# 108 passes of a constant weight on TensorE between a convolution stage and an MLP

**Trace summary.** One profiled execution on the slowest core, in us unless ns is written; L12 is line 12 of the kernel. 1 busy time (PEld: TensorE's weight loads), 2 busy tenths in 40 slices (PEclk: granted clock), 3 DMA queues, 4 the chain that ended last, 5 costly groups with the idle time before them and its releaser, 6 DMA issues.

```text
span 1078.6 us, 21092 instructions
## 1 busy us (share of the span) xinstructions
PE 990.8 (92%) x5574; PEld 717.7 (67%) x5574; DVE 825.5 (77%) x1768; ACT 830.8 (77%) x1724; POOL 411.7 (38%) x353
## 2 busy tenths in 40 slices
PE   3999999999999467999999999999999849999996
PEld 2788888888888355666666666666666427767774
DVE  7777777777777565888888888888887667888885
ACT  2688888888887357898988888888888607787874
POOL 2666676666666153332333333333332001111110
PEclk9999999999999766999999999999999978999999
DMA  8777777777772592555555555555543247999995
GB/s 162 147 183 182 181 179 184 187 187 179 180 179 66 131 225 82 157 175 163 172 162 171 172 162 170 162 171 162 167 136 90 80 110 187 245 248 243 247 244 154
DMA packets 146312, 182.95 MB, mean 170 GB/s; under 512 B 13799, under 2 KB 140424, under 8 KB 143208
## 3 DMA queue, kind: packets, MB, share of 16 engines
q1 hardware_dynamic: 145480, 179.97, 62.5%
q10 hardware_dynamic: 800, 2.61, 1.0%
HBM read 124.28 MB, written 58.25 MB: 169 GB/s over the span
## 4 chain that ended last, share of the span: by engine, by line
PE 71%; DVE 12%; ACT 6%; issue 6%; DMA 3%; DVEq 1%; POOL 0%; ACTq 0%; SPq 0%; POOLq 0%
PE psum L573 22%; PE psum L653 21%; PE psum L643 6%; PE psum L644 6%; PE psum L645 6%; PE psum L552 6%; PE psum L600 3%; DVE arena_r L894 3%; ACT arena L706 2%; ACT arena_r L691 2%; DVE arena L919 1%; DMA arena<-lines_a 1%; DVE arena L923 1%; DVE arena L1079 1%; DVE arena L1068 1%
## 5 line engine op out<-in xcount | busy, mean ns | idle before, releaser
L573 PE MATMUL psum<-arena_r 112*128 112x464 f32 x1536 | 375.2, 386 | 0.3 <-issue 0.2
L573 PEld LDWEIGHTS psum<-arena_r 112*128 112x128 f32 x1536 | 276.8, 190 | 33.9 <-issue 1.1
L653 PE MATMUL psum<-arena,w2s 128*96 128x448 f32 x672 | 266.8, 542 | 2.8 <-DVE w2s L994 2.8
L787 ACT ACTIVATE arena<-psum,b1g 128x448 f32<-128x448 f32 x336 | 201.8, 630 | 58.3 <-PE psum L645 58.2
L497 POOL TENSOR_TENSOR arena_r<-arena,arena_r 96x448 fp32r<-96x448 f32 x112 | 134.1, 1197 | 268.7 <-DVE arena_r L969 194.8
L653 PEld LDWEIGHTS psum<-arena,w2s 128*96 128x96 f32 x672 | 109.8, 164 | 119.1 <-issue 111.8
L643 PE MATMUL psum<-arena_r,w1h 96*128 96x448 f32 x336 | 154.1, 459 | 14.2 <-POOL arena_r L497 13.0
L706 ACT ACTIVATE arena<-psum,bias_a 64x224 f32<-64x224 f32 (+1 forms) x288 | 117.0, 442 | 61.8 <-PE psum L573 50.6
L894 DVE TENSOR_TENSOR arena_r<-psum,arena_r 112x224 fp32r<-112x224 f32 x384 | 127.2, 382 | 48.3 <-ACT arena_r L691 47.5
L691 ACT ACTIVATE arena_r<-psum 112x224 fp32r<-112x224 f32 x384 | 112.6, 355 | 54.8 <-PE psum L552 52.5
L486 POOL TENSOR_TENSOR arena<-arena 128x448 f32<-128x448 f32 x96 | 110.0, 1146 | 109.8 <-DVE arena L923 109.2
(11 more groups left out here) (94 smaller groups left out, 1146.1 us busy)
## 6 DMA issues: line engine op xcount, KB each, us to landing
arena<-lines_a SPq DMA_DIRECT2D x48, 448.0 KB
arena<-in_x_dram SPq DMA_DIRECT2D x48, 392.0 KB
y_scratch<-arena SPq DMA_DIRECT2D x48, 392.0 KB
arena<-in_x_dram SPq DMA_DIRECT2D x112, 168.0 KB, 2.5
z_scratch<-arena SPq DMA_DIRECT2D x112, 168.0 KB, 2.0
arena<-z_scratch SPq DMA_DIRECT2D x48, 392.0 KB
out_dram<-arena SPq DMA_DIRECT2D x48, 392.0 KB
arena_r<-y_scratch SPq DMA_DIRECT2D x98, 168.0 KB, 2.6
```

The costliest lines, as they stand in the source:

```text
L573: mm = nc.tensor.matmul(p_conv[s % 2][:, 0:NCOL], w[:, p, s, TW * k:TW * k + TW], v[:, p, s, slot0 + k:slot0 + k + JP, :].rearrange("p j i ...
L653: mm = nc.tensor.matmul(p_o[k][0:C, 0:CH], w2s[:, p, m, :], hid[:, p, m, CH * t:CH * t + CH], start=(m == 0), stop=(m == MT - 1))
L787: nc.scalar.activation(hid[:, p, m, CH * t:CH * t + CH], p_h[m][:, 0:CH], ACT.Gelu, bias=b1g[:, m:m + 1]).then_inc(gelu_done, 1)
```

**Old kernel.**

| | before |
|---|---|
| median of three runs | 1080.11 us |
| profiled execution, its own time | 1080.37 us |
| its span | 1078.6 us |
| TensorE busy | 990.8 us (92%) |
| ScalarE busy | 830.8 us (77%) |
| VectorE busy | 825.5 us (77%) |
| GpSimd busy | 411.7 us (38%) |

**Computes.**

```python
y = conv_general_dilated(x, dw_w, padding=((3, 3), (3, 3)), feature_group_count=96) + dw_b   # 7 x 7
y = transpose(y, (0, 2, 3, 1))
mu, var = mean(y, -1), mean(square(y - mu), -1)
y = (y - mu) * rsqrt(var + 1e-6) * ln_w + ln_b
y = gelu(einsum('bhwc,cd->bhwd', y, w1) + b1)            # 96 -> 384
gx = sqrt(sum(square(y), axis=(1, 2)))                   # over the pixels of an image
y = gamma * (y * gx / (mean(gx, -1) + 1e-6)) + beta + y
x = x + transpose(einsum('bhwd,dc->bhwc', y, w2) + b2, (0, 3, 1, 2))   # 384 -> 96
out = conv_general_dilated(round_to_fixed(x), power_of_2(weight), padding=((1, 1), (1, 1)),
                           feature_group_count=96) + bq  # 3 x 3
```

**Change tried.** TensorE's program gets a helper that issues matmuls of 96 x 128 weights (the first 128 columns of `w1h`) with all 384 columns of `w1h`, into PSUM bank 7, which nobody reads. It runs 50 of them before the transposes of the statistics and 58 after them. The third number of `WARM` is not used.

```diff
+WARM = (50, 58, 25)
...
         def _(pe):
             pe.wait_ge(consts, 2)
 
+            def keep_warm(passes, to=7):
+
+                for _ in range(passes):
+                    nc.tensor.matmul(bank[to][:, 0:HID], w1h[:, 0:128], w1h[:, :], start=True, stop=True)
+
...
             conv_stage(stages["a"], KA, 0, ((toep_h, xt_h), (toep_h, xt_l), (toep_l, xt_h)), bias_products)
 
 
+            keep_warm(WARM[0])
             pe.wait_ge(stages["a"]["out"], C)
             pe.wait_ge(stat_in, 1)
             for g in range(G):
...
             mm.then_inc(stat_t, 1)
+            keep_warm(WARM[1])
 
             def up(i, p, t):
```

**After the run.** Run time stayed within half a per cent, down by 0.2%.

| | before | after |
|---|---|---|
| median us | 1080.88 (1079.95 to 1082.32, 12 runs) | 1078.82 (1077.33 to 1080.54, 12 runs) |
| profiled execution, its own time | 1080.37 us | 1077.63 us |
| its span | 1078.6 us | 1075.8 us |
| TensorE busy | 990.8 us | 1007.2 us |

The ratio after to before is 0.998, with a 95% interval of 0.9971 to 0.9989: the changed kernel is faster by 2.1 us, and the interval reaches from 1.2 to 3.1 us. TensorE works 16.4 us more, and the kernel is shorter.

What follows compares the result with a forecast made beforehand. Where the change acts, the path was taken to run through VectorE, the transposes, the statistics' store and their broadcast, not TensorE. The terms summed as 1.0 - 2.1, or -1.1 us, to 1079.0 us, range 1076.3 to 1082.3.

Steps and rivals of the forecast that it cites:

- the cost set against it, 1.0 us: At the broadcast of the statistics: a start about 1 us late, entered as 1.0 us in the sum.
- TensorE's clock is low when the added passes begin: Before the transposes of the statistics: clock already fallen to 0.50, or 1.2 GHz; the first stage's last eight transposes take 0.64 us.
- The clock needs about 9 us of work to rise: In the first block: about 25 passes slow (8 us), 25 fast (4.5 us), so the transposes start 3.4 us late.
- Most of that delay is hidden by the store of the statistics, but the broadcast starts 1.0 us late: Behind the transposes: 3.4 us late, but the store needs 2 to 2.5 us, not 4.53; broadcast about 1 us late.
- 13 slow passes are worth 0.16 us each, 2.1 us: In image 0 after 389.56 us: 13 passes that ran at 1.2 GHz each take about 0.16 us less, gaining 2.1 us.
- ScalarE hands the gain on to the sum without a gap: From 394.45 us to the sum at 414.34 us: ScalarE has no real gap, so the 2.1 us reach the second image.
- The gap ahead of the second image, and the slow clock behind it, stay: Ahead of the second image: TensorE's 4.92 us gap, with the slow clock behind it, remains.
- The 58 passes last 10.4 us, up to the first MLP pass: Behind the transposes of the statistics: 58 passes at full clock take 10.4 us, about up to the first MLP pass.

**Why the prediction was right or wrong.**

The main cause of the measured outcome: the passes behind the transposes keep TensorE at 2.4 GHz (or, where they stand alone, bring it there) until the MLP starts. The first tiles of image 0 (448 pixels each) then run at full clock, ScalarE no longer waits 0.49 us ahead of each Gelu there, and the sum over the pixels of image 0, which the second image's work needs, comes earlier. From the second tile to that sum the kernel before took 24.78 us, the changed one 22.42 us. With only the 58 passes added, those behind the transposes of the statistics, it was again 22.42 us, and the kernel took 1078.24 against 1080.07 us (ratio 0.9985, 0.9974 to 0.9995); with only the 50 ahead of those transposes it was 25.57 us, and no gain was measured (1080.08 us, ratio 1.0003, 0.9992 to 1.0014).

The prediction said 1079.0 us and 1.1 us of gain; measured were 1078.82 us and 2.1 us (ratio 0.998, interval 0.9971 to 0.9989, or 1.2 to 3.1 us). The direction and the path of the gain were right, the gain was put at half its size, because the cost set against it, 1.0 us, didn't come. That 1079.0 lies so near to 1078.82 us is in part luck: the prediction started from 1080.11 us for the kernel before, the median of three runs, and twelve runs gave 1080.88 us. Point by point:

- *TensorE's clock is low when the added passes begin.* Right: the granted clock is 0.50 in that stretch, and the last eight transposes of the stage take 0.68 us.
- *The clock needs about 9 us of work to rise.* Wrong, and this is the step that made the first block too long. It was taken from the rise in image 0, where the clock went up at 394.5 us after work from 385.3 us on with a hole of 0.55 us in it. Under the 50 passes it rose after 4.2 us, in a second trace of the same kernel after 6.2 us, in that of the 50 alone after 4.2 us, and under the 58 passes alone after 4.5 us. Where image 0 again began at 1.2 GHz, it rose 9.0 us (store held back, no pass added) and 11.4 us (50 passes alone) after the first MLP pass, each time with a hole of 0.5 to 0.7 us in the work. Whether the hole makes the difference isn't shown: behind the sum, in work without a hole, the rise came anywhere from 4.2 to 7.4 us. The Trainium skill, in "TensorE: Matmul & The Clock Gate", Part 1: The HAM clock gate, puts the rise around 4 us into sustained matmul activity and calls it run-variable; three of the four rises under the added passes agree with it, and the 6.2 us of the other don't fit the half microsecond of spread that the same passage gives. So the 50 passes took 10.8 and 11.8 us instead of 12.5, and the transposes came 1.75 and 2.70 us late, counted from the start of the first stage's last transposes, instead of 3.4.
- *Most of that delay is hidden by the store of the statistics, but the broadcast starts 1.0 us late.* The hiding is right, the size is the term that failed: counted from the first stage's last transposes, the broadcast started 0.1 us earlier than before in the one trace and 0.4 us later in the other, and the second tile of image 0 came 0.02 us later and 0.02 us earlier. The store took 4.53 us in the kernel before, started while the DMA engines were still busy (share 0.93 from 374 to 376 us, 0.78 to 377 us); in the changed one it was issued 1.5 and 2.5 us later and took 2.92 and 2.46 us, which gives back 1.6 and 2.1 us. Had the transposes come 3.4 us late as predicted, a store of 2.46 us would by the same sum have left an estimated 1.3 us. So it was the 9 us for the clock that failed, more than the price of the store. With the store held back 2.6 us by four VectorE operations and no pass added, it took 2.47 us, the second tile came 0.17 us later, and the kernel took 1080.72 against 1080.07 us (ratio 1.0009, 0.9998 to 1.002). The Trainium skill, in "DMA: Bandwidth & Descriptors", Anatomy of one DMA, gives a fit for a DMA issued from GpSimd, about 2.0 us and the bytes at 436 GB/s; for the 196 KB of this store the estimate from it is 2.5 us. The 2.47 us agree with it, though this store comes from ScalarE's queue, while the 2.92 us of the changed kernel lie 0.4 us above it; against the 2.47 us, the 4.53 us of the kernel before contain 2.1 more.
- *13 slow passes are worth 0.16 us each, 2.1 us.* Nearly right: 2.36 and 2.41 us from the second tile to the sum. Of that, 0.60 us fall ahead of the second tile's first Gelu (1.53 us after its first pass before, 0.93 us after) and 1.76 us in the run of twelve Gelus from there to the first sum of squares (8.94 us before, 7.18 us after). With only the 50 passes added, 18 passes were slow there instead of 13, and the stretch grew by 0.79 us, again 0.16 us for each.
- *ScalarE hands the gain on to the sum without a gap.* Right: from the first sum of squares to that matmul it is 14.31 us before and after, and 14.33 us in the second trace of the changed kernel. There the nine passes ahead of the sum, the first tile of image 1, ran at 2.4 GHz instead of 1.2, and TensorE only stood idle for longer, 6.53 instead of 4.92 us. Slow passes cost time where ScalarE waits for them, and it didn't wait for these.
- *The gap ahead of the second image, and the slow clock behind it, stay.* Right in substance: TensorE is idle for 4.92 us there in the kernel before and in the first trace of the changed one, for 6.53 us in the second, and the clock is 0.50 when image 1 goes on in all of them.
- *The 58 passes last 10.4 us, up to the first MLP pass.* Right: 10.35 us. There is no idle time between them and the MLP; they even reach past its start. GpSimd had the first low part ready 0.55 us before the first MLP pass in the one trace and 1.4 us in the other. The second tile, which waits for the broadcast, hid that.

The sum with measured terms is 0.0 minus 2.4 us. The medians give 2.1 us. The single profiled executions give 2.8 us, and the surplus can't be counted as the change's: 1.45 us lie behind the sum, where the clock rose 4.2 us after it instead of 7.4 us, while in the second trace of the same kernel it rose after 6.4 us and only 0.5 us lie there, and with the 50 passes alone 1.0 us lay there without a gain in the medians. Against this the first stage had ended 0.66 us later and 0.3 us were lost in the remainder.

That the 50 passes bring nothing by themselves is shown to within a microsecond or so (interval 0.9992 to 1.0014, from 0.9 us faster to 1.5 us slower). What they bring beside the 58 isn't resolved: with both blocks the ratio is 0.998 and, the same kernel run again, 0.9981 (1077.81 against 1080.07 us), with the 58 alone 0.9985, and the intervals overlap.

**What to carry to other kernels.**

Passes that nobody reads paid here because they ended when real work started, because TensorE set the pace of that work at 1.2 GHz, and because nothing later absorbed the gain; the 58 passes that reached the MLP gave 2.4 us at the next sum, the 50 that left 9 us of idle time before it gave nothing that could be measured. So look first for the next engine's waits: slow passes that nobody waits for aren't worth warming. A delay put ahead of a transfer is not a cost until the transfer's own queue is looked at: here one of 2.6 us cost 0.2 us in the trace, because the store, issued earlier, met busy DMA engines and only took longer. To size an effect of 0.2% from two traces, count from an event shortly before the change and cut the rest into stretches; the spans alone said 2.8 us.

**What the runs showed of the hardware.**

- The clock's steps didn't fall at a fixed place of the program. Around the same last transposes of the first stage the clock fell between 3.4 us ahead of the start of the last eight and 0.1 us behind it in six traces (359.4 to 363.8 us), and the rise behind the same sum came 7.4, 4.2, 4.3, 5.3, 7.3 and 6.4 us after it (the kernel before, the changed one, the 58 passes alone, the 50 alone, the store held back, the changed one again). The stretch behind the sum varied from 10.01 to 11.46 us with it.
- With TensorE idle from 376.8 us on, the clock fell at 380.0 us in the kernel with the 50 passes alone.
- The 58 passes of 384 columns took 10.35 us at 2.4 GHz, 0.18 us each, and 12.38 us where the first 4.5 us of them ran at 1.2 GHz.
- The 196 KB store took 4.53 and 4.67 us when it was issued 11 us after the start of the first stage's last eight transposes, and 2.92, 2.74, 2.47 and 2.46 us when it was issued 1.5 to 2.7 us later than that.
